# Context differences by DMA and GpSimd, maxima over three banks, projections one body ahead, in a cross-attention and FFN kernel

## The edit

The first feature row is loaded a second time, spread to all 128 partitions by a DMA with a broadcast source, into c0 (in the memory of wm and wp, which are loaded later). GpSimd subtracts it, c_in - c0, into diff; ScalarE rounds diff to c_hi. The product with minus_c0 and ScalarE's second read are gone. A loop body works on 1284 or 1280 columns at a time: three products of 428 columns into three banks and one maximum over them, for each of the eight token blocks, from banks 0 to 2 and 3 to 5 in turn; the first four bodies take three ranges that overlap by two columns twice. While body i multiplies groups 2i and 2i + 1, the groups after them lie in c_in, are projected, subtracted and rounded; the last body projects groups 0 and 1, which are loaded again. The shift of the softmax goes into row 0 of y_lo instead of y_hi, and the product that reads it is the third of each first score. Several constants of GpSimd are made later.

```diff
+UW = (BODY * P + VR) // 3
+UCOLS = (0, (BODY * P - UW) // 2, BODY * P - UW)
+UCOLS_LAST = (0, UW, 2 * UW)
...
+        c0 = wm[:, 0:SLOTS * GC].rearrange("p (u c) -> p u c", c=GC)
+        c_last, c0_last = wp[:, 0, :], wp[:, 1, :]
...
+        def unit_bank(m):
+
+            return 3 * ((m + 1) % 2)
...
+            def load_group(u, cols):
+
+                sp.dma_start(c_in[:, u, :], t["ctxT"][:, cols]).then_inc(c_in_s[u], 16)
+                sp.dma_start(c0[:, u, :], t["ctxT"][0:1, cols].to_broadcast([P, GC])).then_inc(c0_in[u], 16)
...
-            with sp.Fori(0, ITERS) as i:
...
+            load_group(1, slice(GC, 2 * GC))
+            with sp.Fori(0, ITERS - 1) as i:
                 for u in range(SLOTS):
+                    sp.wait_ge(diff_ready, i * SLOTS + u + 2)
+                    sp.sem_inc(moved_on, 1)
                     sp.wait_ge(kvp_ready, i * PAIRS + (4, 6)[u])
...
+                    load_group(u, bass.ds(i * (SLOTS * GC) + (SLOTS + u) * GC, GC))
+            for u in range(SLOTS):
+                sp.wait_ge(kvp_ready, (ITERS - 1) * PAIRS + (4, 6)[u])
+                sp.wait_ge(diff_ready, (ITERS - 1) * SLOTS + u + 2)
+                sp.dma_start(c_in[:, u, :], t["ctxT"][:, u * GC:(u + 1) * GC]).then_inc(c_in_s[u], 16)
...
+            def subtract_first(u, loads):
+
+                pool.wait_ge(c_in_s[u], loads)
+                pool.wait_ge(c0_in[u], loads)
+                pool.sem_inc(waited, 1)
+                g.tensor_tensor(diff[:, u, :], c_in[:, u, :], c0[:, u, :], ALU.subtract).then_inc(diff_ready, 1)
...
+            subtract_first(0, 16)
+            pool.wait_ge(last_in, 32)
+            g.tensor_tensor(diff_last, c_last, c0_last, ALU.subtract).then_inc(diff_ready, 1)
+            subtract_first(1, 16)
+            for j in range(NH):
+                pool.wait_ge(y_high, j + 1)
+                g.tensor_tensor(y_lo[:, half(j)], y[:, half(j)], y_hi[:, half(j)].bitcast(F32), ALU.subtract)\
+                 .then_inc(y_split, 1)
+            low(diff_last, slice(VT * P, TILES * P), 2)
+            with pool.Fori(0, ITERS - 1) as i:
+                for u in range(SLOTS):
+                    low(diff[:, u, :], bass.ds(i * (SLOTS * GC) + u * GC, GC), i * SLOTS + u + 2)
+                    pool.wait_ge(diff_lo, i * SLOTS + u + 2)
+                    subtract_first(u, i * 16 + 32)
+            for u in range(SLOTS):
+                group = (ITERS - 1) * SLOTS + u
+                low(diff[:, u, :], slice(group * GC, (group + 1) * GC), group + 2)
...
+            def round_diff(dst, src, count):
+
                 act.wait_ge(diff_ready, count)
...
-            def copy_diff(u, count):
-                act.wait_ge(diff_lo, count)
...
-                    for step in ("pspdsps", "pspds")[u]:
...
+                at = {"p": 0, "s": 0, "d": 0}
+                base = 0 if last else (i + 1) * BODY
+                for step in "dpspspdspsps":
+                    nth = at[step]
+                    at[step] += 1
+                    if step == "d" and not last:
+                        round_diff(c_hi[:, bass.ds(((i + 1) * SLOTS + nth) * GC, GC)], diff[:, nth, :], (i + 1) * SLOTS + nth + 2)
+                    elif step == "p":
+                        projections(nth % 2, tiles_at(base + 2 * nth), 2, i * PAIRS + nth + 2 + KVP_CREDIT)
...
-            round_diff(c_hi[:, 0:GC], 2)
+            round_diff(c_hi[:, 0:GC], diff[:, 0, :], 1)
             ln_root(0, 1)
             round_y(0)
             ln_root_square(0, 1)
-            copy_diff(0, 2)
+            round_diff(c_hi[:, VT * P:TILES * P], diff_last, 2)
+            round_diff(c_hi[:, GC:2 * GC], diff[:, 1, :], 3)
             round_y(1)
...
-                a.activation(y_hi[0:1, half(j)], ps[0:1, 7 - j, :], ACT.Copy, scale=-1.0).then_inc(shift_set, 1)
+                a.activation(y_lo[0:1, half(j)], ps[0:1, 7 - j, :], ACT.Copy, scale=-1.0).then_inc(shift_set, 1)
...
+            def maxima(i, tokens):
                 for m in tokens:
...
+                    bank = unit_bank(m)
+                    v.tensor_reduce(pmax[:, i, m:m + 1], ps[:, bank:bank + 3, 0:UW], AX_XY, ALU.max)\
                      .then_inc(pass1_free, 1)
...
+                for b, col in enumerate(cols):
+                    ins = mm(ps[:, unit_bank(m) + b, 0:UW], w, c_hi[:, bass.ds(col, UW)],
                              start=True, stop=True)
                 ins.then_inc(pass1, 1)
...
+                pe.wait_ge(diff_hi, i * SLOTS + 3)
+                for m in range(LT):
+                    if not last and m == 1:
+                        pe.wait_ge(ln_out, NH)
+                    elif not last and m == LT // NH:
+                        pe.wait_ge(y_high, NH)
+                    rough(m, [i * (BODY * P) + at for at in (UCOLS_LAST if last else UCOLS)], i * LT + m + 1)
+                    for _ in range((1, 1, 2, 1, 1, 2, 1, 1)[m]):
+                        u, at = divmod(tile, GT)
+                        if at == 0:
+                            pe.wait_ge(c_in_s[u], i * 16 + 32)
+                        bank, nth = tile // 2 % 2, tile // 4
+                        project(bank, tile % 2, c_in[:, u, at * P:(at + 1) * P], i * (3, 2)[bank] + nth + 1 + bank, tile % 2 == 1)
+                        tile += 1
...
+                    out = ps[:, 2 * buf + j, :]
+                    mm(out, hi, y_hi[:, half(j)], start=True, stop=False)
+                    mm(out, lo, y_hi[:, half(j)], start=False, stop=False)
                     if first:
                         pe.wait_ge(shift_set, j + 1)
...
+                    mm(out, hi, y_lo[:, half(j)], start=False, stop=True).then_inc(s_ready, 1)
```

More of the change, by code:

```diff
@@ L38 @@
 GC = GT * P
-HC = GC // 2
 SLOTS = 2
@@ L44 @@
 GROUPS = VT // GT
-LC = (GC + VR) // 2
+UW = (BODY * P + VR) // 3
+UCOLS = (0, (BODY * P - UW) // 2, BODY * P - UW)
+UCOLS_LAST = (0, UW, 2 * UW)
 PAIRS = BODY // 2
@@ L70 @@
 LN_EXP_SET = 6
-LN_BANKS = (((0, 1), (2, 3)), ((0, 6), (1, 7)), ((4, 6), (5, 7)), ((4, 0), (5, 1)), ((4, 6), (5, 7)), ((0, 2), (1, 3)))
+LN_BANKS = (((3, 4), (0, 1)), ((0, 6), (1, 7)), ((4, 6), (5, 7)), ((4, 0), (5, 1)), ((4, 6), (5, 7)), ((0, 2), (1, 3)))
 NUM_BANKS = (4, 5, 6, 7)
@@ L94, in build @@
         mean_w = sb("mean_w", [P, P])
-        minus_c0 = sb("minus_c0", [P, P])
         head_mask = sb("head_mask", [P, P])
@@ L144, in build @@
         e_sum = sb("e_sum", [P, L])
-        pmax = sb("pmax", [P, GROUPS, LT])
+        pmax = sb("pmax", [P, ITERS, LT])
         row_max = sb("row_max", [P, LT], F32R)
@@ L240, in build @@
         c_in_s = [sem(f"c_in_s{u}") for u in range(SLOTS)]
+        c0_in = [sem(f"c0_in{u}") for u in range(SLOTS)]
+        last_in = sem("last_in")
+        moved_on = sem("moved_on")
         wt_in = [sem(f"wt_in{u}") for u in range(SLOTS)]
@@ L279, in build @@
         diff_hi = sem("diff_hi")
-        diff_copied = sem("diff_copied")
         diff_lo = sem("diff_lo")
@@ L380, in _ @@
                 sp.dma_start(x[:, half(j)], t["xT"][:, half(j)]).then_inc(x_in[j], 16)
-            sp.dma_start(c_in[:, 1, 0:P], t["ctxT"][:, VT * P:TILES * P]).then_inc(c_in_s[1], 16)
+            def load_group(u, cols):
+                sp.dma_start(c_in[:, u, :], t["ctxT"][:, cols]).then_inc(c_in_s[u], 16)
+                sp.dma_start(c0[:, u, :], t["ctxT"][0:1, cols].to_broadcast([P, GC])).then_inc(c0_in[u], 16)
+            load_group(0, slice(0, GC))
             for dst, name in ((w_kv[:, 0, :], "wk"), (w_kv[:, 1, :], "wv")):
                 sp.dma_start(dst, t[name]).then_inc(w_in, 16)
-            with sp.Fori(0, ITERS) as i:
+            last = slice(VT * P, TILES * P)
+            sp.dma_start(c_last, t["ctxT"][:, last]).then_inc(last_in, 16)
+            sp.dma_start(c0_last, t["ctxT"][0:1, last].to_broadcast([P, P])).then_inc(last_in, 16)
+            load_group(1, slice(GC, 2 * GC))
+            with sp.Fori(0, ITERS - 1) as i:
                 for u in range(SLOTS):
+                    sp.wait_ge(diff_ready, i * SLOTS + u + 2)
+                    sp.sem_inc(moved_on, 1)
                     sp.wait_ge(kvp_ready, i * PAIRS + (4, 6)[u])
-                    col = i * (SLOTS * GC) + u * GC
-                    sp.dma_start(c_in[:, u, :], t["ctxT"][:, bass.ds(col, GC)]).then_inc(c_in_s[u], 16)
+                    load_group(u, bass.ds(i * (SLOTS * GC) + (SLOTS + u) * GC, GC))
[3 more added lines that the diff above has]
+                sp.dma_start(c_in[:, u, :], t["ctxT"][:, u * GC:(u + 1) * GC]).then_inc(c_in_s[u], 16)
             sp.dma_start(gamma_r[:], t["gamma"].partition_broadcast(P)).then_inc(row_in, 16)
@@ L410, in pass2_loads @@
                     if i == 0:
-                        sp.wait_ge(diff_lo, SLOTS + 2 + u)
+                        sp.wait_ge(diff_lo, 2 + u)
                     else:
@@ L427, in _ @@
                 pass2_loads(i)
-            sp.wait_ge(diff_lo, GROUPS + 1 + SLOTS)
+            sp.wait_ge(diff_lo, GROUPS + 1)
```

(112 more changed lines are left out.)

3 lines of the change are left out of this document (removed).

## The program it belongs to

```python
# x: 1024 x 128, ctx: 6404 x 128, float32, one batch
x = x + softmax(layernorm(x) @ ctx.T) @ ctx            # the change is in this step ...
x = x + ffn_topk(layernorm(x))
x = x + linear_attention(layernorm(x),                 # ... and in the projections of this one
                         k=layernorm(ctx @ wk), v=layernorm(ctx @ wv))
x = x + moe(layernorm(x))
```

## Where the time went without the edit

| what | value |
| --- | --- |
| time, median of 3 runs | 356.14 us (354.3 to 356.89) |
| the profiled execution | 356.56 us, span 354.8 us |
| busy shares PE, DVE, ACT, POOL | 95%, 75%, 64%, 45% |
| first and last maximum of pass 1 | start 15.45 us, end 79.7 us |
| 48 to 56 us: busy PE, DVE, ACT, POOL | 7.30, 7.57, 7.49, 2.77 us |
| granted TensorE clock in pass 1 | 1.00 |

### One profiled run, no edit

How to read it: one execution, slowest core, us unless ns; L and a number is a source line. 1 busy time by engine, 2 the same in 40 slices (tenths; PEclk the granted TensorE clock), 3 DMA queues, 4 the chain that set the end, 5 groups by cost and what they waited for, 6 DMA issues and landing times.

```text
span 354.8 us, 5272 instructions
## 1 busy us (share of the span) xinstructions
PE 337.9 (95%) x1461; PEld 246.4 (69%) x1461; DVE 264.6 (75%) x448; ACT 226.3 (64%) x560; POOL 157.9 (45%) x136
## 2 busy tenths in 40 slices
PE   8999999989999999999999999999999996989994
PEld 5787777767788888888888888554576862757661
DVE  5799999997998988898898888950458366864232
ACT  2898988997877777777777777464553055633220
POOL 6342213133499683967653994111301700207850
PEclk9999999999999999999999999999997699999998
DMA  4110220690303305133033000000000002019902
GB/s 136 37 50 27 74 74 14 186 307 9 111 1 112 104 8 177 61 117 111 3 108 111 0 15 0 2 0 0 2 0 0 3 0 67 0 43 233 208 1 65
DMA packets 10764, 22.83 MB, mean 64 GB/s; under 512 B 2116, under 2 KB 3528, under 8 KB 10744
## 3 DMA queue, kind: packets, MB, share of 16 engines
q1 hardware_dynamic: 10288, 22.44, 21.3%
q10 hardware_dynamic: 456, 0.16, 0.2%
HBM read 15.32 MB, written 0.59 MB: 45 GB/s over the span
## 4 chain that ended last, share of the span: by engine, by line
PE 81%; ACT 10%; DVE 5%; issue 2%; ACTq 0%; POOL 0%; POOLq 0%; DVEq 0%
PE ps L1244 11%; PE ps L1369 7%; PE ps L1370 7%; PE ps L1364 7%; PE ps L1362 7%; PE ps L1363 7%; PE ps L1371 6%; PE ps L1617 4%; PE ps L1285 4%; PE ps L1296 4%; ACT junk L699 4%; PE ps L1400 3%; PE ps L1608 2%; PE ps L1606 2%; PE ps L1607 2%
## 5 line engine op out<-in xcount | busy, mean ns | idle before, releaser
L756 ACT ACTIVATE e_hi<-ps 128x512 fp32r<-128x512 f32 (+1 forms) x102 | 60.7, 596 | 33.8 <-PE ps L1364 33.8
L976 DVE TENSOR_TENSOR e_lo<-ps,e_hi 128x512 fp32r<-128x512 f32 (+1 forms) x102 | 69.9, 685 | 16.4 <-ACT ps L757 16.4
L979 DVE TENSOR_TENSOR e_sum<-ps,e_sum 128x512 f32<-128x512 f32 (+1 forms) x102 | 69.3, 679 | 0.0
L960 DVE TENSOR_REDUCE pmax<-ps 128x1 f32<-128x640 f32 (+1 forms) x80 | 62.0, 821 | 2.0 <-PE ps L1296 1.8
L757 ACT ACTIVATE ps<-ps 128x512 f32<-128x512 f32 (+1 forms) x102 | 60.9, 597 | 0.0
L1296 PE MATMUL ps<-c_hi,y_hi 128*128 (+2 forms) x160 | 48.9, 387 | 3.9 <-ACT c_hi L672 2.4
L1364 PE MATMUL ps<-y_hi,w_lo 128*128 128x512 f32 x102 | 40.7, 399 | 0.0
L1362 PE MATMUL ps<-y_hi,w_hi 128*128 128x512 f32 x102 | 40.4, 396 | 0.0
L1363 PE MATMUL ps<-y_lo,w_hi 128*128 128x512 f32 x102 | 40.2, 394 | 0.0
L1370 PE MATMUL ps<-e_lo,cn_hi 128*128 128x512 f32 x100 | 39.7, 397 | 0.0
L1369 PE MATMUL ps<-e_hi,cn_hi 128*128 128x512 f32 x100 | 39.6, 396 | 0.1
(11 more groups left out here) (248 smaller groups left out, 645.0 us busy)
## 6 DMA issues: line engine op xcount, KB each, us to landing
z<-share_rows SPq DMA_DIRECT2D x16, 256.0 KB, 7.5
c_in<-in_ctxT SPq DMA_DIRECT2D x10, 320.0 KB, 2.9
w_hi<-c_hi SPq DMA_DIRECT2D x10, 320.0 KB, 2.5
w_lo<-c_lo SPq DMA_DIRECT2D x10, 320.0 KB, 3.1
c_in<-in_ctx SPq DMA_DIRECT2D x10, 320.0 KB, 3.4
wm<-in_wmT SPq DMA_DIRECT2D x1, 768.0 KB, 4.8
wp<-in_wpT SPq DMA_DIRECT2D x1, 768.0 KB, 7.0
e<-in_e_win SPq DMA_DIRECT2D x1, 576.0 KB, 3.9
```

The costliest lines, as they stand in the source:

```text
L756: a.activation(e_hi[rows, buf, half(j)], bank, ACT.Exp)
L960: v.tensor_reduce(pmax[:, group, m:m + 1], ps[:, bank:bank + 2, 0:width], AX_XY, ALU.max)\
L976: v.tensor_tensor(e_lo[rows, buf, half(j)], bank, e_hi[rows, buf, half(j)].bitcast(F32), ALU.subtract).then_inc(p_ready, 1)
L979: v.tensor_tensor(e_sum[rows, half(j)], bank, e_sum[rows, half(j)], ALU.add)\
```

## On the chip

New time over old: 0.9966, so close to no change.

The changed kernel takes 354.53 us (median of 20 runs, 352.91 to 356.21) where the kernel before takes 355.86 us (20 runs beside it): a ratio of 0.9966, 95% interval 0.9950 to 0.9982. It is 1.33 us faster, which counts as within 1%; the forecast was 4.1 us. The profiled execution took 354.52 us, its span is 352.8 us.

The account below looks back on a forecast made before the run. The prediction took VectorE's maxima to bound pass 1. Its terms, -6.9 us for merged maxima, +3.0 for the wait in body 0 and -0.2 for earlier scores, summed to -4.1 us: 352.0 us, range 350.0 to 354.6.

Parts of the forecast that it names:

- the start: Beginning of pass 1, up to the first maximum: the prediction's sum holds no term for a later start there.
- VectorE sets the pace: Pass 1: merged maxima cost about 1.433 us, a body 11.5 instead of 12.85 us, five bodies 57.3 instead of 64.2: -6.9 us.
- ScalarE would wait in body 0 for GpSimd: Pass 1, body 0: group 2 subtracted only about 21.1 us, fifth maximum near 23.6 instead of 21.4 us; +3.0 us in all.
- Starting the scores before the shift: Pass 2: starting its scores before the softmax shift returns about 0.2 us.
- The strongest rival: Pass 1: every body waits at the first projection for ScalarE's last eviction, bodies stay 12.85 us; 358 us, no own chance given.

## Review

### Why the prediction was wrong

The gain that was forecast was made, and nearly all of it was given back. Merging the maxima and emptying TensorE's order saved 7.4 us of pass 1; 3.9 us went to waits in the first two loop bodies, 2.1 us to a later start, 0.6 us to a later head of pass 2. The profile counts 0.8 us gained up to the first weighted sum; the medians differ by 1.33 us, 354.53 against 355.86 us. The step of the prediction that failed most is the start, for which it put nothing.

- VectorE sets the pace, and a maximum over 1284 columns costs 1.433 us: the mechanism was right. The trace shows 1.403 us, 25 in a row from 37.33 us without a wait. The term was forecast at -6.9 and measured at -7.4 us; of these, 5.6 us are shorter maxima and 1.8 us are the old waits between maxima. The price of a column, put at 1.04 ns, does not come out of the two times named for it ((0.82 - 0.68) us over 128 columns is 1.09 ns), but it was near: the mean durations, 1.486 us for 1284 columns and 0.820 us for 640, give 1.03 ns, and maxima back to back, 1.403 and 0.766 us, give 0.99 ns.
- ScalarE would wait in body 0 for GpSimd, which has the low part of y (y_lo) and two low parts of the context to make before it subtracts group 2, and this would cost 3.0 us: the mechanism was right, the size was short, 3.9 us. About 2.2 us were forecast at the fifth maximum and 0.8 us behind it. The wait ahead of the fifth was 1.27 us, as the late start had moved the maxima too (2.41 us in the run whose start was 1.76 us earlier); the three behind it were 2.26 us. ScalarE, late by 4.2 us, held up the first projection of body 1, 1.35 us for VectorE; the 0.42 and 0.49 us that follow stand beside rough products at a granted clock of 0.50, and no run separates the two. With GpSimd's split of y moved behind the loop, all else unchanged, the idle time fell to 0.57 us and the kernel took 352.59 us, 1.9 us less by the medians and 2.6 us by the ratios to the kernel before.
- Nothing was forecast for the start: this is the term that failed most, +2.1 us. The prediction counted the added operations and not the added transfers and their order. The broadcast rows of the first two groups and the last tile are 704 KB, asked for in the same microseconds as the weights, and the first group's load and its row now stand ahead of the weights. VectorE, whose order puts the centring of the weights ahead of y, waited 5.1 us for the second weight, which came at 8.7 instead of 5.7 us; TensorE idled with it and ran the first rough products at 1.2 GHz. With those broadcast loads left out, and the first groups subtracted from themselves so that every operation was kept, the weight came at 6.9 us, the first maximum started at 15.75 instead of 17.51 us and the kernel took 352.83 us, 1.7 us less by the medians and 1.2 us by the ratios. Moving the two weights ahead in the queue didn't help (355.14 us): then another weight and the context came late, and the last step of y stood 1.2 us for GpSimd.
- Starting the scores before the shift would give 0.2 us back: this does not show in the trace, where the first low part of an exponential (e_lo) starts 2.74 us behind the last maximum, 2.71 us before. The head of pass 2 lost 0.6 us instead. The split of its first values was what it waited for (0.66 us), and their load stood behind 1.7 MB of weights that are needed far later. These late loads are asked for from 11.5 us before the end of the last maximum, where it was 14.7 us in the kernel before, so they and the values had less time. With the weights requested ahead of the first context group and GpSimd's split of y behind the loop, the kernel took 352.43 us; with the eight late loads moved behind the first groups of pass 2 on top of that, it took 351.43 us, and the first weighted sum followed the last maximum by 3.5 instead of 5.9 us.
- The strongest rival that the prediction named, ScalarE never catching up after its late start so that every body waits (358 us), did not come: in the changed kernel itself 25 maxima run without a wait from 37.33 us, and with GpSimd's split of y moved there are 34.

The main cause of the small gain, then, is at the two ends of pass 1 and not in its pace: 6.6 of the 7.4 us saved were given back there. The largest part, 3.9 us, are waits that GpSimd's order sets: they fell to 0.57 us when its split of y was moved. With GpSimd's order and the two orders of loads changed, the same merged maxima give 351.43 us, 4.7 us under the kernel before.

The 2.1 us of the start have more than one cause. In the changed kernel y ends 0.8 us later than before, and VectorE then waits 1.15 us for the first rough products, which start when ScalarE has rounded the second group and take 1.44 us at the low clock (0.84 us at the full one, without the broadcast loads). As far as the runs show, taking one away is not enough: with the split of y moved, the first products ran at the full clock, but y stood for GpSimd and the first maximum started at 17.61 us; with the weights first, the split moved and GpSimd held back, y ended 0.35 us earlier than in the changed kernel, but the first products took 1.43 us at the low clock and the first maximum started at 17.56 us. What stays open is how the 2.1 us divide. Nor was an early start tried together with GpSimd's new order and without the broadcast rows.

### What to carry to other kernels

When a loop gets shorter, look at what was hidden beside its two ends: the first operands of the first body and the loads for the next stage have as much to do as before, in less time. An operation moved to an engine that was idle still has a place in that engine's order; put what the next engine waits for ahead of what is needed a stage later. And count the bytes that a change adds in the microseconds in which the weights come in.

### What the runs showed of the hardware

An operation of VectorE with two operands in SBUF stood still while GpSimd worked on SBUF. The last step of y takes 0.69 us alone; beside a subtraction of GpSimd it took 1.42 to 1.91 us in three runs, beside two low parts 2.08 to 2.10 us in three, and each time it ended 0.54 to 0.56 us after GpSimd's operation, so that most of its 0.69 us came only then. In the run with the split of y moved, GpSimd's low parts ran to 15.18 + 1.96 = 17.14 us, and the step ended at 17.70. With GpSimd held back by two waits both steps took 0.69 us, the first at a DMA share of 0.83 between 12 and 14 us, so it wasn't the transfers. The maxima, which read PSUM, kept their 1.40 us while GpSimd subtracted.

The Trainium skill says of this, on the page SBUF — State Buffer, sections Who interferes with whom and Summary: rules for kernel authors, that a VectorE instruction with two SBUF inputs contends with a GpSimd instruction that reads SBUF, and that the second to issue blocks until the first is done, while DMA never contends with a compute engine. This case's traces agree with both: 2.10 us beside GpSimd, 0.69 us without it, and 0.69 us beside busy DMA engines.

A broadcast row is not a small transfer: 320 KB from one row of 2.5 KB took 3.5 us to land (median of ten), the full 320 KB of a context group 2.9 us (median of twelve). Each row was asked for right behind a group, so some of the 3.5 us may be the group's own transfer.
